# Reordering GpSimd's work in the projections of an attention layer, and moving some placement copies to it

## What was changed

GpSimd's list had the four low parts of pieces 4 to 7 in front of the first `rotated`. Now each `rotated` of items 0 to 3 comes first and one low part follows it; ScalarE's high parts of these pieces are spread over the same items. For the last two items (6 and 7), ScalarE makes four placement copies instead of eight, and GpSimd makes the other four (`place_upper`): those of item 6 behind the last `rotated`, those of item 7 at the end of its list.

```diff
--- before.py
+++ after.py
@@ -158,6 +158,7 @@
     QUAD = P // HD
     assert len(ITEMS) == NKV and 2 * PER == 8
 
+    SHARED = (len(ITEMS) - 2, len(ITEMS) - 1)
     LAST_PIECES = {NT: (2 * PER, 2 * PER + 1), NT + 1: (2 * PER + 2, 2 * PER + 3)}
 
     def width(i):
@@ -180,6 +181,7 @@
     s_mm, s_rd, s_v, s_qr = m_.sem("products"), m_.sem("rope_read"), m_.sem("v"), m_.sem("rotated")
     s_qt, s_qhi, s_qlo = m_.sem("q_transposed"), m_.sem("q_hi"), m_.sem("q_lo")
     s_placed_hi, s_placed_lo = m_.sem("hi_placed"), m_.sem("lo_placed")
+    s_placed_upper = m_.sem("upper_hi_placed")
 
     def weights(c):
 
@@ -236,21 +238,32 @@
             pool.wait_ge(s_rd, i + 1)
             cols = slice(0, width(i))
             pool.tensor_tensor(straight[:, i % 2, cols], straight[:, i % 2, cols], crossed[:, i % 2, cols], ALU.add).then_inc(s_qr, 1)
+
+        def place_upper(i):
+            pool.wait_ge(s_qhi, i + 1)
+            pool.wait_ge(s_qr, len(ITEMS))
+            for quad in range(QUAD):
+
+                after(pool, s_placed_upper, QUAD * SHARED.index(i) + quad)
+                pool.tensor_copy(place(i, quad, 2), tiles(qs[:, i % 2, 0, 0:width(i)], quad)).then_inc(s_placed_upper, 1)
         for ones in (slice(0, HD), slice(2 * HD, 3 * HD)):
             pool.memset(va[:, :, :, ones], 1.0).then_inc(s_ones, 1)
-        for c in range(PER, 2 * PER):
-            w_lo(c)
         for i in range(len(ITEMS)):
             if i in LAST_PIECES:
                 for c in LAST_PIECES[i]:
                     w_lo(c)
             rotated(i)
+            if i < PER:
+                w_lo(PER + i)
+            if i - 1 in SHARED:
+                place_upper(i - 1)
 
             pool.dma_start(ka[96:128, i, :], d["keyrows"]).then_inc(s_rows, 16)
 
         pool.wait_ge(s_stored, 16 * 2 * NT)
         pool.wait_ge(s_xn, NT)
         pool.dma_start(qa[96:97, :, :, :].rearrange("p g h n -> p (g h n)"), d["flagrow"]).then_inc(s_rows, 16)
+        place_upper(SHARED[-1])
         pool.wait_ge(s_rows, 16 * (NKV + 1))
 
     def scalar(act):
@@ -280,7 +293,7 @@
             act.activation(qs[:, i % 2, 0, 0:width(i)], ps[:, PR[i % RING], 0:width(i)], ACT.Copy).then_inc(s_qhi, 1)
             act.wait_ge(s_qhi, i + 1)
             for quad in range(QUAD):
-                for row in ((0, 1) if ITEMS[i][1] == KV else (0, 2)):
+                for row in ((0,) if i in SHARED else (0, 1) if ITEMS[i][1] == KV else (0, 2)):
                     act.activation(place(i, quad, row), tiles(qs[:, i % 2, 0, 0:width(i)], quad), ACT.Copy).then_inc(s_placed_hi, 1)
         def deviation(a, b):
             act.wait_ge(s_var, b // 2)
@@ -293,11 +306,11 @@
         deviation(2, 4)
         for t in range(1, NT):
             x_hi(t)
-        for c in range(PER, 2 * PER):
-            w_hi(c)
         for i in range(len(ITEMS)):
             if ITEMS[i][1] == KV:
                 v_out(i)
+            if i < PER:
+                w_hi(PER + i)
             if i + 1 in LAST_PIECES:
                 for c in LAST_PIECES[i + 1]:
                     w_hi(c)
```

## What the kernel has to compute

```python
x = x + 0.5 * ffn(layernorm(x))
x = x + attn(layernorm(x), wq, wk, wv, wo)      # 32 heads, 8 key/value heads, head size 32
x = x + 0.5 * ffn(layernorm(x))
# inside attn
q = (h @ wq.T).reshape(b, s, 32, 32).transpose(0, 2, 1, 3)
k = (h @ wk.T).reshape(b, s, 8, 32).transpose(0, 2, 1, 3)
v = (h @ wv.T).reshape(b, s, 8, 32).transpose(0, 2, 1, 3)
q = q * cos + rotate_half(q) * sin
k = k * cos + rotate_half(k) * sin
```

## The kernel as it stood

| what | value |
|---|---|
| time, median of 3 (lowest, highest) | 671.97 us (671.3, 672.61) |
| the profiled execution: its time, span of its slowest core | 671.29 us, 669.6 us |
| spans of the eight cores | 662.6 to 669.6 us |
| busy: TensorE, VectorE, ScalarE, GpSimd | 89%, 74%, 64%, 14% |
| granted TensorE clock, 320 to 328 us | 1.00 |
| granted TensorE clock, 328 to 340 us and 340 to 348 us | 0.62, 0.71 |
| TensorE busy, 328 to 340 us | 0.00 of 12.00 us |
| TensorE busy, 348 to 360 us | 12.00 of 12.00 us |
| last transposition of the stage ends, attention's first row | 383.71 us, 392.70 us |

### Profiler output for the unedited kernel

How to read it: one execution, slowest core, us unless ns; L and a number is a source line. 1 busy time by engine, 2 the same in 40 slices (tenths; PEclk the granted TensorE clock), 3 DMA queues, 4 the chain that set the end, 5 groups by cost and what they waited for, 6 DMA issues and landing times. The chain is left out here.

```text
span 669.6 us, 8655 instructions; the slowest of 8 cores (662.6 to 669.6 us)
## 1 busy us (share of the span) xinstructions
PE 597.7 (89%) x3312; PEld 472.2 (71%) x3312; DVE 495.9 (74%) x837; ACT 427.0 (64%) x445; POOL 92.0 (14%) x93
## 2 busy tenths in 40 slices
PE   0497999999999999996569649999999799999997
PEld 0375778777878888884457527656568699997886
DVE  5989999999987999767226958688737656555542
ACT  5679998999969999821248854556653244444330
POOL 0000000000000000001345514355650000000000
PEclk9997999999999999996879955899999799999999
DMA  8953454454577654545041030001234445445541
GB/s 251 320 209 126 158 188 158 160 217 157 197 221 260 216 191 158 199 161 165 21 115 56 14 125 33 33 33 32 65 87 143 158 133 171 170 159 180 183 140 63
DMA packets 31017, 97.51 MB, mean 146 GB/s; under 512 B 4176, under 2 KB 5328, under 8 KB 30624
## 3 DMA queue, kind: packets, MB, share of 16 engines
q1 hardware_dynamic: 30560, 96.40, 42.1%
q0 software_dynamic: 416, 0.56, 0.4%
HBM read 70.73 MB, written 26.21 MB: 145 GB/s over the span
## 5 line engine op out<-in xcount | busy, mean ns | idle before, releaser
L636 ACT ACTIVATE f_wf<-f_wf 128x2048 f32<-128x2048 f32 (+1 forms) x144 | 244.3, 1763 | 13.2 <-DVE f_wf L757 12.2
L916 PE MATMUL f_ps<-f_xt,f_hilo 128*128 128x512 f32 x528 | 126.4, 396 | 4.2 <-DVE f_hilo L780 4.2
L947 PE MATMUL f_ps<-f_hilo,f_ht 128*128 128x512 f32 x528 | 121.7, 390 | 0.0
L916 PEld LDWEIGHTS f_ps<-f_xt,f_hilo 128*128 128x128 f32 x528 | 100.9, 191 | 28.3 <-DVE f_hilo L780 4.6
L947 PEld LDWEIGHTS f_ps<-f_hilo,f_ht 128*128 128x128 f32 x528 | 99.3, 188 | 21.2
L1109 DVE TENSOR_TENSOR f_hilo<-f_wf,f_hilo 128x1024 fp32r<-128x1024 f32 x44 | 53.9, 1225 | 41.2 <-ACT f_hilo L1198 41.2
L1198 ACT ACTIVATE f_hilo<-f_wf 128x1024 fp32r<-128x1024 f32 x44 | 46.4, 1055 | 32.4 <-PE f_ps L1274 31.7
L1249 PE MATMUL f_ps<-f_xt,f_hilo 128*128 128x256 f32 x528 | 66.8, 282 | 0.0
L1249 PEld LDWEIGHTS f_ps<-f_xt,f_hilo 128*128 128x128 f32 x528 | 64.9, 189 | 0.2
L1274 PE MATMUL f_ps<-f_hilo,f_ht 128*128 128x512 f32 x264 | 62.4, 396 | 0.0
L1274 PEld LDWEIGHTS f_ps<-f_hilo,f_ht 128*128 128x128 f32 x264 | 49.3, 188 | 11.7
(11 more groups left out here) (169 smaller groups left out, 818.1 us busy)
## 6 DMA issues: line engine op xcount, KB each, us to landing
f_wf<-codes SPq DMA_DIRECT2D x44, 512.0 KB, 4.9
weights<-f_wf SPq DMA_DIRECT2D x44, 512.0 KB, 2.6
f_wf<-weights SPq DMA_DIRECT2D x44, 512.0 KB, 3.7
qkv_wnat<-w_qkv SPq DMA_DIRECT2D x12, 512.0 KB, 5.1
at_wnat<-w_o SPq DMA_DIRECT2D x8, 512.0 KB, 3.7
f_under_h<-x SPq DMA_DIRECT2D x4, 512.0 KB, 9.2
f_under_x<-x SPq DMA_DIRECT2D x1, 2048.0 KB, 12.8
x<-f_under_x SPq DMA_DIRECT2D x8, 256.0 KB, 3.5
```

What stands on the lines that cost most here:

```text
L636: act.activation(chunk(i), chunk(i), ACT.Prelu, scale=scale, bias=bias, alpha=alpha).then_inc(s_chain, 1)
L916: pe.matmul(out, w[wi][:, k, :], xt[:, xi, k, :], start=(k == 0 and wi == 0 and xi == 0), stop=False)
L947: ins = pe.matmul(out, ht[:, hi, j, t * P:(t + 1) * P], w[wi][:, jj, :], start=(j == 0 and hi == 0 and wi == 0), stop=False)
```

## Expected

The prediction took TensorE's front wait and ScalarE's last placement to bound the projection stage. Front gains, less the fifth-item wait, and the earlier end summed to 5 to 11 us, likeliest 8: 664.0 us, range 660.5 to 668.0.

## Timing with the edit

Change in run time: -1.2%.

The changed kernel takes 663.89 us (663.19 to 664.3, four runs) against 672.25 us beside it (671.3 to 672.61, four runs): the ratio is 0.9877, with a 95% interval of 0.986 to 0.9894. That is 8.4 us, or 1.2%, less. The profiled execution took 664.3 us, with a span of 662.6 us on its slowest core, core 5.

A forecast was written before the change was run, and what follows sets the result against it.

The forecast's parts named there:

- The front frees 9.4 us: Front of the projection stage: the first transposition can run near 331 us, freeing about 9.4 of TensorE's 12.46 us wait.
- Perhaps 1.8 us more: Products right after TensorE's front wait: they took 7.55 us instead of 5.74, so perhaps 1.8 us more is freed.
- A wait of 3 to 4 us inside the fifth item's products: Middle of the stage: the fourth low part stands behind the third item's placement on ScalarE, paying back 3 to 4 us.
- The last products end about 8 us earlier: End of the stage's products on TensorE: after the gain in front and the part paid back, about 8 us earlier.
- GpSimd ends last, at 381 to 387 us: End of the stage: GpSimd's eight copies, 0.48 to 1.29 us each, start near 375 and end at 381 to 387, against 392.4.
- GpSimd's copies and VectorE's casts might block each other: End of the stage: copies and casts block each other, a copy takes over 2.5 us, eight end near 396 us.
- The path to a slower kernel: End of the stage: with copies over 2.5 us each through blocking, the kernel takes 675 us; chance of slower 0.03.
- the likeliest sum of 8 us: Whole projection stage: total gain of 5 to 11 us, likeliest 8, giving the predicted 664.0 us.

## Looking back

### Why the prediction was right, and where it was off

The main cause of the gain is the wait in front of the first transposition. Before, TensorE stood idle for 12.18 us (middle of the eight cores) because GpSimd's first addition came behind four low parts of weights. After, it waits 3.10 us. With the new order alone (ScalarE making all placement copies again) that wait was 3.10 us too and the kernel took 664.13 us, against 671.6 us beside it; with the shared placement alone, and the old order, it stayed 12.27 us and the kernel took 667.78 us. And with nothing of the order changed but that one addition moved in front of the four low parts (placement shared), the wait was 3.10 us and the kernel took 664.03 us. In the stage, from the start of that wait to attention's first row, this single move gave 4.2 us of the 6.2 us that the whole order gave (62.5 us with the placement alone, 58.3 us with the move, 56.3 us with the whole change).

Point by point:

- **The front frees 9.4 us**, TensorE's wait for the first addition. Right: 9.08 us, on every core within half a microsecond.
- **Perhaps 1.8 us more, since the next products would not be slow.** This held on half the cores only. Before the change these 24 matmuls took 7.04 to 8.35 us; after it four cores ran them in 5.70 to 5.74 us and four in 6.99 to 8.40 us, all behind the same idle time of 3.1 us. And the clock was lost again further on, which the prediction did not count.
- **A wait of 3 to 4 us inside the fifth item's products**, for a low part whose high part stands behind placement copies in ScalarE's list. Right: 3.86 to 3.89 us on every core. Its cause was right too: with ScalarE's high parts of two pieces moved one item earlier, the wait was gone on seven cores of eight, the stretch from the first transposition to the last products fell from 42.55 to 39.34 us, and the kernel took 658.32 us, a ratio of 0.9811.
- **The last products end about 8 us earlier.** This is the term that was mis-sized: it was 6.4 us, the 9.08 us of the wait less the 2.72 us by which the stretch from the first transposition to the end of the last products grew (39.83 to 42.55 us). The wait inside the fifth item brought slow matmuls with it. On the core whose clock row is shown below, the last six matmuls of the fifth item took 2.90 us (six took 1.61 to 1.63 us elsewhere at full clock), and the next 24 took 7.15 us instead of 5.84. Against that the kernel before had lost 2.1 us in items six and seven (waits of 0.35, 0.57 and 1.17 us), which the change did not have.
- **GpSimd ends last, at 381 to 387 us, a copy costing 0.48 to 1.29 us.** The end came inside the range, where ScalarE had ended at 392.43 us before: 384.53 us on the slowest core, 0.72 us a copy. The range itself does not come out of its terms, as eight copies at 0.48 to 1.29 us from 375 us on end at 379 to 385 us. GpSimd's copies began at 377.80 us, and it issued two DMAs between them, 1.02 us that the prediction did not count. The stretch from the end of the last products to attention became 1.80 us shorter. ScalarE's end moved more, but GpSimd's copies of the last item stand behind those of the item before, and attention begins 1.05 us behind GpSimd's last copy where it began 0.27 us behind ScalarE's.
- **GpSimd's copies and VectorE's casts might block each other.** They did only a little: two groups of four casts took 3.25 and 2.43 us, where the same casts took 2.40 and 1.76 us with ScalarE making all copies. GpSimd's copies were at 0.72 us each in every kernel that had them. The path to a slower kernel needed more than 2.5 us a copy.

The mechanism was right, but that 663.89 us lies only 0.1 us from the predicted 664.0 us is luck. The last products ended 6.4 us earlier where 8 us were forecast, and the end of the stage, for which the likeliest sum of 8 us had in effect added nothing, gave 1.80 us: two misses of nearly the same size and opposite sign. A time and a stage also disagreed by about 2 us in other kernels here (the new order alone took 7.5 us less, with a stage 5.7 us shorter).

The clock, by the windows of core 4 after the change (stretch; length; busy time and instructions of the engines; granted clock; share of DMA; GB/s): full in front of the wait, 0.50, so the lower level of 1.2 GHz, in the six matmuls behind it, and 0.80 over the next item. The three rows of TensorE's timeline below the windows are of the same core.

```profile
329.00:341.00 12.00, 12.00 (x56) 9.88 (x57) 8.80 (x14) 10.84 (x24) 7.74 (x7) 1.00 0.36 98
341.00:345.00 4.00, 4.00 (x18) 2.91 (x16) 3.87 (x8) 3.77 (x10) 3.26 (x3) 1.00 0.17 21
345.00:349.00 4.00, 0.11 (x2) 0.11 (x1) 0.08 (x1) 3.32 (x4) 2.58 (x2) 0.87 0.37 126
349.00:352.00 3.00, 3.00 (x9) 2.31 (x9) 0.14 (x1) 0.00 (x0) 2.98 (x3) 0.50 0.51 121
352.00:359.00 7.00, 7.00 (x27) 5.56 (x26) 4.19 (x8) 5.72 (x11) 5.35 (x4) 0.80 0.52 153
```

```profile
340.60 4.44 PE L410 MATMUL f_ps<-qkv_wt,qkv_xt 128*128 128x512 f32 x18
348.92 2.90 PE L410 MATMUL f_ps<-qkv_wt,qkv_xt 128*128 128x512 f32 x6 [3.89 <-POOL qkv_wt L235]
...
351.90 7.15 PE L410 MATMUL f_ps<-qkv_wt,qkv_xt 128*128 128x512 f32 x24
```

The clock fell while TensorE was idle: the stretch from 345 to 349 us, of which TensorE was busy for 0.11 us, has a mean of 0.87, so it fell about 1 us before 349 us, some 3 us after the matmuls had ended at 345.04 us (an estimate from these two figures). The Trainium skill, "TensorE: Matmul & The Clock Gate", section "What's actually happening", says that the clock has just these two levels. The durations agree, as 24 matmuls take 5.7 to 5.8 us at a granted 1.00, and six take 2.90 us at 0.50 where they took 1.61 to 1.63 us at 1.00.

### What to carry to other kernels

An engine that works through a list in order should first do what another engine waits for next, and then what is needed an item later: here one addition of 0.73 us stood behind four instructions of 2.4 us, and moving that single one gave two thirds of what the whole reordering gave in the stage (4.2 of 6.2 us). When such work is spread out, follow both engines of the chain: a low part is only as early as the high part that stands in the other engine's list, and here 3.9 us of 9.1 were lost to that. A wait of TensorE costs more than its length where the clock falls in it or behind it, so price the matmuls behind it as well: on the core of the windows above, the six behind the wait took 1.3 us longer than at full clock, and the next 24 another 1.3 us. Last, where a change is worth 2 us in a kernel of 660 us, read it from the stage on all eight cores; the time of the slowest core also holds what unchanged code does.

### What the runs showed of the hardware

VectorE's casts from one place of SBUF to another, 0.28 us each when alone, stretch while GpSimd subtracts. In the kernel before, one took 5.23 us: it started at 366.1 us and ended at 371.34, and two low parts of GpSimd ended at 371.18. The instructions of the casts' line and GpSimd's row in the kernel before (first the shortest, middle and longest duration in ns; then the timeline):

```profile
L365 DVE CAST qkv_ka<-qkv_qs x16: 284/289/5227, 342.0 to 366.1; 32x256 fp32r<-32x256 f32 x16
```

```profile
366.43 4.75 POOL L233 TENSOR_TENSOR qkv_wt<-qkv_wnat,qkv_wt 128x1024 fp32r<-128x1024 f32 x2
```

GpSimd's subtractions took 2.33 to 2.46 us each in all kernels, and its additions of 128x512 between 1.25 and 1.48 us, so nearly all the loss was VectorE's. The Trainium skill, "SBUF — State Buffer", section "SBUF: two separate sides", says that GpSimd and an operation of VectorE in a mode with two ports share a pair of ports as an exclusive lock, which whoever starts first holds for its whole instruction. Casts that last until GpSimd is done agree with a lock. Who gets it does not come out by that rule here: by the rows the cast started first, at 366.1 us against 366.43 us, while GpSimd was still issuing a DMA (365.88 to 366.40 us), and yet it waited through both subtractions. It was so on all eight cores of the kernel before (5.20 to 5.25 us), and no run here takes it apart. Why the same idle time of 3.1 us left TensorE at full clock on four cores and not on the other four stays open as well.
